# Four attention layers on eight cores: VectorE takes the maximum first, and the third layer's scores in two rounded passes

## The chip, the cores and the metric

The kernel runs on all 8 NeuronCores of one Trainium2 chip, as one program without communication between the cores. Each core has five engines with a queue of instructions each, which wait for one another by semaphores: TensorE (matmuls, written to the eight banks of PSUM), VectorE, ScalarE, GpSimd, and SyncE, which issues most DMAs. The metric is the device time of the slowest core in microseconds (us).

## The reference

Two images of 32 x 32 tokens with 768 channels go through four attention layers, each `x = x + layer(_gn(x))`, with a group norm without weights ahead. All have 12 heads of width 64; softmax is over the keys. Cut to its core:

```python
# layer 0: 7x7 neighbourhood attention, 4 key/value heads shared by 12 query heads, no bias
# layer 1: dense attention with relative positions
attn = jnp.einsum('bqc,bkc->bqk', q * scale, k)
attn = attn + rel_h[:, :, :, :, None] + rel_w[:, :, :, None, :]      # from q and two tables
out = jnp.einsum('bqk,bkc->bqc', jax.nn.softmax(attn, axis=-1), v)
out = out @ proj_w.T + proj_b
# layer 2: the same without relative positions
scores = jnp.einsum('bhnd,bhmd->bhnm', q, k) * scale
out = jnp.einsum('bhnm,bhmd->bhnd', jax.nn.softmax(scores, axis=-1), v)
# layer 3: as layer 1, with other tables
```

Everything is float32.

## The kernel before, in words

Cores 0 to 3 work on the first image and 4 to 7 on the second. Each core computes the first three layers for its whole image (1024 tokens), and the last layer for its own quarter of the queries (256 tokens) against all keys. "First" to "fourth" layer below are `u.layer` 0 to 3; `kind` is 0 for the first, 1 for the second and third, 2 for the fourth.

Numbers are kept near float32 by splitting: ScalarE rounds a tensor to a "high" part of type float32r, the rest is rounded to a "low" part by VectorE or GpSimd, and a product is made of three matmuls, high x high, low x high and high x low, added in PSUM. This holds for projections (L412 to L414), scores (L589 to L591) and the output projection (L665 to L667). In the values product (L631) the high and low parts of the values stand side by side in the stationary operand, so high and low probabilities make two matmuls.

A head's queries have 128 rows: 64 of the query, and 64 more that hold the relative terms (second and fourth layer), the mask (first) or zeros (third, by a memset on GpSimd, L1224). The keys' 64 lower rows (`ma[D:P]`) hold a one-hot pattern of rows and columns, written once at the start (L1002), and the lower rows of the keys' low part (`ml[D:P]`) hold zeros. So the third layer multiplies 64 rows by zeros.

A tile is 128 queries of a head against its keys: 96 tiles in each of the first three layers, 24 in the fourth. In the dense layers a tile has 1024 keys. Step s of a layer's loop does the following, each engine in this order:

- TensorE: `fill(s)`, the next head pair's keys and values (projections into one bank, `pjb`, and transposes of the values, L470), a few matmuls a step; `score(s)`; `turn` of tile s - 2 (s - 4 in the first layer), eight transposes of its probabilities into `ptb`; in every second step `values` for two tiles.
- ScalarE: the copy of a finished output group (`out_read`), fill, the rounding of the queries, the high part of the turned tile, the exponential of tile s with its sum (L875).
- VectorE: the reciprocal of the last tile's sum (`invert(s - 1)`, L1117), the second half of the output addition (`out_add`, L1136, every fourth tile, every second in the fourth layer), the fill's part (the keys' low part, `k_read`, L1050, and the values' low part, `v_read`, L1058), the negated maximum of tile s (`reduce(s)`, L1112), the low part of the turned tile (L1125).
- GpSimd: the tile times its reciprocal (L1244), and low parts of weights and queries.

The order in each queue is fixed by the program; nothing is scheduled at run time. TensorE's waits that matter here: `fill` waits for `v_done` (the values' low part) before it reuses `pjb` for the keys, for `k_low` (the keys' low part) before the second half of the keys and before the next pair's values, `turn` waits for `scaled` and `low_done`, and `score(s)` waits for the exponential of tile s - 2 (s - 1 in the fourth layer, s - 4 in the first). The fill of a head pair lasts sixteen steps in the second and third layer: projections in steps 0 to 5 and 8 to 13, transposes of the values in steps 6 and 7, nothing in 14 and 15. In the fourth layer it lasts four steps, projections in all and transposes in the last. The last pair of a layer has no successor to fill in.

Of the kernel before, what the change touches and what calls it, by code (L numbers as in the profile page):

```python
# [39 lines left out]
REL = (False, True, False, True)  # L40
KV = (KV_PAIRS0, PAIRS, PAIRS)
# [74 lines left out]
def by_kind(local, dense, quarter):  # L116
# [13 lines left out]
    "rel_zero": (0, 0, 1, 0),  # L130
# [78 lines left out]
def build(nc, xT_in, wq_in, wk_in, wv_in, wo_in, params_in, rel_in, rel_own_in,  # L209
          onehot_in, mask_in, ident_in, ind_in, indT_in, own_in, x_mid, out):  # L210
    with ExitStack() as ctx:
# [114 lines left out]
        def _(sp):  # L326
# [18 lines left out]
            for u in units:  # L345
                for place, (what, n) in enumerate(blocks(u.layer)):
# [8 lines left out]
                    if REL[u.layer] and place == 2:  # L355
                        sp.wait_ge(S["xn_ready"], u.at("xn_ready", CH))
                        if u.kind == 1:
                            sp.dma_start(probs[0:D, 0:2, :].rearrange("p a b -> p (a b)"), rel_in).then_inc(S["rel_in"], 16)
                        else:
                            sp.dma_start(probs[0:D, 0:2, :].rearrange("p a b -> p (a b)"), rel_own_in) \  # L360
                                .then_inc(S["rel_in"], 16)
# [10 lines left out]
        def _(pe):  # L372
# [33 lines left out]
            def unit(u):  # L406
# [165 lines left out]
                def score(g):  # L572
# [3 lines left out]
                    if place == 0:  # L576
                        pe.wait_ge(S["s_low"], u.at("s_low", part + 1))
                    if t == 0:
                        pe.wait_ge(S["k_low"], u.at("k_low", 4 * (kv // 2) + 3 + kv % 2))
# [5 lines left out]
                    for at in range(0, P * len(tiles), HALF):  # L585
                        wide = min(HALF, P * len(tiles) - at)
                        keys = slice(tiles[0] * P + at, tiles[0] * P + at + wide)
                        psum = bank[:, at:at + wide]
                        pe.matmul(psum, q_high, ma[:, kv % 3, keys], start=True, stop=False)  # L589
                        pe.matmul(psum, q_low, ma[:, kv % 3, keys], start=False, stop=False)  # L590
                        mm = pe.matmul(psum, q_high, ml[:, kv % 3, keys], start=False, stop=True)  # L591
# [104 lines left out]
        def _(act):  # L696
# [31 lines left out]
            def unit(u):  # L728
# [7 lines left out]
                def q_read(i, n, bank, cols):  # L736
                    act.wait_ge(S["q_ps"], u.at("q_ps", i + 1))
                    act.activation(x[0:D, n, 0, cols], bank, ACT.Identity, bias=bq8[0:D, n:n + 1],
# [47 lines left out]
                else:  # L786
# [28 lines left out]
                    elif kind:  # L815
                        act.wait_ge(S["rel_zero"], u.at("rel_zero", 1))
                    else:
                        act.wait_ge(S["mask_in"], u.at("mask_in", 16))
# [113 lines left out]
        def _(dve):  # L932
# [81 lines left out]
            def unit(u):  # L1014
# [25 lines left out]
                def q_read(i, n, bank, cols):  # L1040
                    dve.wait_ge(S["bq_ready"], u.at("bq_ready", 1))
                    dve.wait_ge(S["q_ps"], u.at("q_ps", i + 1))
                    dve.tensor_scalar(x[0:D, n, 1, cols], bank, SCALE, bq8[D:P, n:n + 1],
                                      ALU.mult, ALU.add).then_inc(S["q_dve"], 1)

                def k_read(n, h, e, bank):
# [3 lines left out]
                    dve.scalar_tensor_tensor(ml[0:D, head % 3, cols], bank[e * D:(e + 1) * D, :],  # L1050
# [14 lines left out]
                if kind == 2:  # L1065
# [4 lines left out]
                    for g in range(2):  # L1070
                        v_read(0, g, setup_bank(g))
                    for g in range(OWN_ROWS):
# [72 lines left out]
                for s in range(u.last_steps() + 1):  # L1145
                    if kind < 2 and 0 <= s - (u.tiles + VALUE[kind] - 2) < 2:
                        pair_low(s - (u.tiles + VALUE[kind] - 2))
                    if 1 <= s <= u.tiles:
# [4 lines left out]
                    if s < u.tiles:  # L1153
                        reduce(s)
# [48 lines left out]
        def _(pool):  # L1203
# [9 lines left out]
            def unit(u):  # L1213
# [4 lines left out]
                if kind == 1 and not REL[u.layer]:  # L1218
                    pool.wait_ge(S["xn_ready"], u.at("xn_ready", CH))
                    for slot in range(2):  # L1220
                        pool.wait_ge(S[f"stored{slot}"], u.at(f"stored{slot}", 0))
                    for place in range(splits - 2, splits):
                        pool.wait_ge(S[f"w_low{place % 2}"], u.at(f"w_low{place % 2}", place // 2 + 1))
                    pool.memset(heads[D:P], 0.0).then_inc(S["rel_zero"], 1)  # L1224
                    pool.wait_ge(S["rel_zero"], u.at("rel_zero", 1))
# [136 lines left out]
```

## Time and profile before

| what | us |
|---|---|
| median of 3 runs | 1774.32 |
| lowest and highest | 1773.35, 1774.36 |
| the profiled execution | 1772.6 |
| its span on the slowest core (core 7) | 1770.8 |
| spans of the eight cores | 1762.8 to 1770.8 |
| TensorE busy | 1622.5 (92%) |
| VectorE busy | 1037.1 (59%) |
| ScalarE busy | 926.0 (52%) |
| GpSimd busy | 556.2 (31%) |

The profile is of one execution. In its rows PE is TensorE's matmuls and PEld its weight loads, DVE is VectorE, ACT is ScalarE, POOL is GpSimd and SP is SyncE. Matmuls are pipelined: the time shown for one is longer than its distance to the next, so distances of starts are what a step costs. The granted clock (PEclk) is a share of 2.4 GHz: 1.00 is that level, 0.50 is 1.2 GHz.

The chain of work that ended last lies on TensorE for 73% of the span, on VectorE for 11% and on ScalarE for 7%.

### The profile page before, as it was taken

To read this page: it belongs to the slowest core of one execution; us is meant where nothing else is said; L and a number is where in the kernel's file an instruction comes from. 1 tells how busy PE (TensorE), PEld (TensorE's weight loads), DVE (VectorE), ACT (ScalarE), POOL (GpSimd) and SP (SyncE) were. 2 spreads that over 40 slices of the span, in tenths; PEclk is the share of its full clock that TensorE was granted. 3 is DMA by queue.
4 is the path that set the end of the run, shared out by engine and by line. 5 is a ranking of instruction groups with operands and counts; after the bars stand their busy time and mean duration, and the time that the engine had idled before them with its cause. 6 is when DMAs were issued, how large, how long until landed. Compare 5 with 4: busy or idle time off the path is not lost.

```text
span 1770.8 us, 23969 instructions; the slowest of 8 cores (1762.8 to 1770.8 us)
## 1 busy us (share of the span) xinstructions
PE 1622.5 (92%) x9116; PEld 1361.3 (77%) x9116; DVE 1037.1 (59%) x1768; ACT 926.0 (52%) x1703; POOL 556.2 (31%) x483
## 2 busy tenths in 40 slices
PE   1898877979999999999997999999999999799997
PEld 1677776856378888888875878888888887578886
DVE  4227777442456667667865237666676774735553
ACT  1237776122366666667832246666666761345552
POOL 0135452211033343334421253333433422233321
PEclk9999999989999999999998999999999999889999
DMA  3410000411000000000023110000000002110001
GB/s 110 107 45 1 1 1 33 157 54 36 9 19 10 10 19 10 10 10 1 1 100 114 36 36 16 12 10 10 19 10 1 1 34 101 48 54 28 28 10 54
DMA packets 20913, 60.57 MB, mean 34 GB/s; under 512 B 2912, under 2 KB 3936, under 8 KB 20672
## 3 DMA queue, kind: packets, MB, share of 16 engines
q1 hardware_dynamic: 17648, 51.44, 9.7%
q10 hardware_dynamic: 3152, 7.61, 1.1%
q8 instruction: 73, 1.20, 0.3%
q14 instruction: 40, 0.33, 0.1%
HBM read 51.96 MB, written 7.08 MB: 33 GB/s over the span
## 4 chain that ended last, share of the span: by engine, by line
PE 73%; DVE 11%; ACT 7%; issue 5%; DMA 3%; POOL 1%; SPq 0%; ACTq 0%; DVEq 0%
PE pvb L631 11%; PE ptb L606 9%; PE pjb L412 5%; PE scb L589 5%; PE scb L591 5%; PE scb L590 5%; PE pjb L413 4%; PE pjb L414 4%; PE scb L412 3%; DVE negmax L1112 3%; PE scb L413 3%; PE scb L414 3%; ACT probs L875 3%; PE scb L665 3%; PE scb L666 2%
## 5 line engine op out<-in xcount | busy, mean ns | idle before, releaser
L1244 POOL TENSOR_SCALAR probs<-probs,rinv 128x1024 f32<-128x1024 f32 (+2 forms) x312 | 296.3, 950 | 607.1 <-DVE rinv L1117 606.9
L1112 DVE TENSOR_REDUCE negmax<-scb 128x1 f32<-128x1024 f32 (+2 forms) x312 | 312.8, 1003 | 192.8 <-PE scb L591 190.5
L868 ACT ACTIVATE high<-ptb 128x512 fp32r<-128x512 f32 (+2 forms) x528 | 279.5, 572 | 222.0 <-PE ptb L606 220.4
L1125 DVE TENSOR_TENSOR low<-ptb,high 128x512 fp32r<-128x512 f32 (+2 forms) x528 | 326.3, 651 | 19.8 <-ACT high L868 18.2
L875 ACT ACTIVATE probs<-scb,negmax 128x1024 f32<-128x1024 f32 (+2 forms) x312 | 295.3, 946 | 68.6 <-DVE negmax L1112 67.1
L1207 POOL TENSOR_TENSOR wlow<-wraw,whigh 128x768 fp32r<-128x768 f32 x82 | 150.9, 1840 | 517.5 <-ACT whigh L720 517.3
L606 PE MATMUL ptb<-ident,probs 128*128 128x128 f32 x1992 | 274.8, 276 | 25.1 <-DVE low L1125 25.1
L606 PEld LDWEIGHTS ptb<-ident,probs 128*128 128x128 f32 x1992 | 233.6, 141 | 68.3 <-issue 23.0
L631 PE MATMUL pvb<-high,vop 128*128 128x256 f32 (+1 forms) x1032 | 266.0, 294 | 18.6 <-DVE x L1136 10.4
L631 PE MATMUL pvb<-low,vop 128*128 128x256 f32 (+1 forms) x1032 | 255.0, 284 | 0.0
L589 PE MATMUL scb<-ma,sa 128*128 128x512 f32 (+2 forms) x528 | 211.6, 401 | 5.5 <-ACT probs L875 5.3
L631 PEld LDWEIGHTS pvb<-high,vop 128*128 128x128 f32 x1032 | 198.6, 192 | 23.3 <-issue 17.9
L591 PE MATMUL scb<-ml,sa 128*128 128x512 f32 (+2 forms) x528 | 202.3, 383 | 0.0
L590 PE MATMUL scb<-ma,sl 128*128 128x512 f32 (+2 forms) x528 | 201.5, 382 | 0.0
L631 PEld LDWEIGHTS pvb<-low,vop 128*128 128x128 f32 x1032 | 199.5, 193 | 0.0
L412 PE MATMUL pjb<-xh,whigh 128*128 128x512 f32 x348 | 146.2, 420 | 10.2 <-issue 6.1
L413 PE MATMUL pjb<-xl,whigh 128*128 128x512 f32 x348 | 139.0, 399 | 0.0
L414 PE MATMUL pjb<-xh,wlow 128*128 128x512 f32 x348 | 138.5, 398 | 0.0
L720 ACT ACTIVATE whigh<-wraw 128x768 fp32r<-128x768 f32 x82 | 68.9, 840 | 114.7 <-PE scb L667 76.9
L412 PE MATMUL scb<-xh,whigh 128*128 128x512 f32 x276 | 113.2, 410 | 9.5 <-DVE xl L987 5.9
L1237 POOL TENSOR_TENSOR sl<-x,sa 128x512 fp32r<-128x512 f32 (+1 forms) x84 | 101.2, 1209 | 61.7 <-ACT sa L828 61.7
L589 PEld LDWEIGHTS scb<-ma,sa 128*128 128x128 f32 x528 | 101.2, 192 | 22.6 <-issue 5.7
(135 smaller groups left out, 2399.0 us busy)
## 6 DMA issues: line engine op xcount, KB each, us to landing
wraw<-wq_in SPq DMA_DIRECT2D x24, 384.0 KB, 3.3
wraw<-wo_in SPq DMA_DIRECT2D x24, 384.0 KB, 4.0
wraw<-wk_in SPq DMA_DIRECT2D x20, 384.0 KB, 3.2
wraw<-wv_in SPq DMA_DIRECT2D x20, 384.0 KB, 3.2
x_mid<-x ACTq DMA_DIRECT2D x12, 512.0 KB, 4.9
probs<-x_mid SPq DMA_DIRECT2D x12, 512.0 KB, 3.8
x<-xT_in SPq DMA_DIRECT2D x6, 512.0 KB, 11.1
x<-mask_in SPq DMA_DIRECT2D x1, 3072.0 KB, 21.5
```

The lines of the kernel that those rows point to most:

```text
L412: pe.matmul(bank, w_high, xh[:, c, cols], start=(c == 0), stop=False)
L413: pe.matmul(bank, w_high, xl[:, c, cols], start=False, stop=False)
L589: pe.matmul(psum, q_high, ma[:, kv % 3, keys], start=True, stop=False)
L590: pe.matmul(psum, q_low, ma[:, kv % 3, keys], start=False, stop=False)
L591: mm = pe.matmul(psum, q_high, ml[:, kv % 3, keys], start=False, stop=True)
L606: mm = pe.transpose(bank_of(kind, g, b, slice(at, at + P)), prob[:, i * P:(i + 1) * P], ident[:])
L631: mm = pe.matmul(pvb[:, 0, col + both[0] * P:col + (both[-1] + 1) * P], vop[:, kv // 2 % 2, kt, kv % 2].rearrange("p a d -> p (a d)"), src ...
L868: act.activation(split_of(high, kind, g, cols), bank_of(kind, g, b, cols), ACT.Copy).then_inc(S["high_done"], 1)
L875: act.activation(prob_of(kind, g, t), score_of(kind, g, t), ACT.Exp, bias=negmax[:, g % COLS:g % COLS + 1], accum_out=rsum[:, g % COLS:g % ...
L1112: dve.tensor_reduce(negmax[:, g % COLS:g % COLS + 1], score_of(kind, g, t), AX.X, ALU.max, negate=True).then_inc(S["max_done"], 1)
L1125: dve.tensor_tensor(split_of(low, kind, g, cols), bank_of(kind, g, b, cols), split_of(high, kind, g, cols).bitcast(F32), ALU.subtract) \
L1244: pool.tensor_scalar(prob, prob, rinv[:, g % COLS:g % COLS + 1], 1.0, ALU.mult, ALU.mult) \
```

## The change

Two things are changed.

The first concerns the third layer only (`BARE`). Its queries' lower 64 rows now hold the query once more instead of zeros, and the keys' lower 64 rows hold the keys' low part instead of the one-hot pattern. So the matmul of the high queries with `ma` adds high x high and high x low, and that of the low queries adds low x high and low x low: two matmuls instead of three. The memset of zeros goes; ScalarE and VectorE write each query twice; the one-hot pattern is loaded again before the fourth layer and cast into `ma` by three VectorE instructions.

The second concerns all layers: on VectorE the maximum of tile s stands at the head of the step.

```diff
+BARE = (False, False, True, False)
...
-    "rel_zero": (0, 0, 1, 0),
+    "onehot_in": (0, 0, 0, 16), "onehot_back": (0, 0, 0, 3),
...
                         sp.wait_ge(S["xn_ready"], u.at("xn_ready", CH))
+                        if BARE[u.layer - 1]:
+                            sp.dma_start(probs[D:P, 0, :], onehot_in).then_inc(S["onehot_in"], 16)
...
+                    if g == 0 and RAISED["onehot_back"][u.layer]:
+                        pe.wait_ge(S["onehot_back"], u.at("onehot_back", 3))
...
+                        if BARE[u.layer]:
+                            pe.matmul(psum, q_high, ma[:, kv % 3, keys], start=True, stop=False)
+                            mm = pe.matmul(psum, q_low, ma[:, kv % 3, keys], start=False, stop=True)
+                            continue
                         pe.matmul(psum, q_high, ma[:, kv % 3, keys], start=True, stop=False)
                         pe.matmul(psum, q_low, ma[:, kv % 3, keys], start=False, stop=False)
                         mm = pe.matmul(psum, q_high, ml[:, kv % 3, keys], start=False, stop=True)
...
                     act.wait_ge(S["q_ps"], u.at("q_ps", i + 1))
+                    if BARE[u.layer]:
+                        act.activation(x[D:P, n, 0, cols], bank, ACT.Identity, bias=bq8[0:D, n:n + 1], scale=SCALE)
...
                     dve.wait_ge(S["q_ps"], u.at("q_ps", i + 1))
+                    if BARE[u.layer]:
+                        dve.tensor_scalar(x[D:P, n, 1, cols], bank, SCALE, bq8[D:P, n:n + 1], ALU.mult, ALU.add)
...
-                    dve.scalar_tensor_tensor(ml[0:D, head % 3, cols], bank[e * D:(e + 1) * D, :],
+                    low_part = ma[D:P, head % 3, cols] if BARE[u.layer] else ml[0:D, head % 3, cols]
+                    dve.scalar_tensor_tensor(low_part, bank[e * D:(e + 1) * D, :],
...
                         v_read(0, g, setup_bank(g))
+                    dve.wait_ge(S["onehot_in"], u.at("onehot_in", 16))
+                    for i in range(3):
+                        dve.tensor_copy(ma[D:P, i, :], probs[D:P, 0, :]).then_inc(S["onehot_back"], 1)
...
+                    if s < u.tiles:
+                        reduce(s)
                     if 1 <= s <= u.tiles:
                         invert(s - 1)
                     if u.out_of(s - 1) is not None:
                         out_add(u.out_of(s - 1))
                     fill(s)
-                    if s < u.tiles:
-                        reduce(s)
                     if 0 <= s - TURN[kind] < u.tiles:
                         low_parts(s - TURN[kind])
...
-                    pool.memset(heads[D:P], 0.0).then_inc(S["rel_zero"], 1)
-                    pool.wait_ge(S["rel_zero"], u.at("rel_zero", 1))
```

How VectorE's queue reads in step 7 of a head pair in the second layer before; `vop` are the values, `negmax` the maximum, `rinv` the reciprocal, `x` the output, `low` the low part of the turned tile:

```order
L1117 RECIPROCAL rinv<-rsum 128x1 [waits exp_done]
L1136 TENSOR_TENSOR x<-pvb,x 64x512 [waits o_act]
L1058 TENSOR_TENSOR vop<-pjb,vop 128x8x64 [waits v_high]
L1112 TENSOR_REDUCE negmax<-scb 128x1 [waits score_ps]
L1125 TENSOR_TENSOR low<-ptb,high 128x512 [waits high_done] x2
```

The same step in the changed kernel, whose lines have other numbers:

```order
L1128 TENSOR_REDUCE negmax<-scb 128x1 [waits score_ps]
L1133 RECIPROCAL rinv<-rsum 128x1 [waits exp_done]
L1152 TENSOR_TENSOR x<-pvb,x 64x512 [waits o_act]
L1071 TENSOR_TENSOR vop<-pjb,vop 128x8x64 [waits v_high]
L1141 TENSOR_TENSOR low<-ptb,high 128x512 [waits high_done] x2
```

The maximum, with its wait for the scores, moved from behind the values' low part to the head of the step.

The last step of a head pair in the fourth layer before, on VectorE; `ml` is the keys' low part:

```order
L1117 RECIPROCAL rinv<-rsum 128x1 [waits exp_done]
L1050 SCALAR_TENSOR_TENSOR ml<-pjb,par,ma 64x512 [waits k_high] x2
L1058 TENSOR_TENSOR vop<-scb,vop 128x8x64 [waits v_high] x2
L1112 TENSOR_REDUCE negmax<-scb 128x1 [waits score_ps]
L1125 TENSOR_TENSOR low<-ptb,high 128x512 [waits high_done] x2
```

And in the changed kernel:

```order
L1128 TENSOR_REDUCE negmax<-scb 128x1 [waits score_ps]
L1133 RECIPROCAL rinv<-rsum 128x1 [waits exp_done]
L1063 SCALAR_TENSOR_TENSOR ml<-pjb,par,ma 64x512 [waits k_high] x2
L1071 TENSOR_TENSOR vop<-scb,vop 128x8x64 [waits v_high] x2
L1141 TENSOR_TENSOR low<-ptb,high 128x512 [waits high_done] x2
```

Here the keys' low part, too, moved behind the maximum.

## Rows read from the trace of the kernel before

**Rows 1.** Stretches, each layer's loop: us, busy of five engines (instructions), clock, DMA
```profile
125.00:300.00 175.00, 146.41 (x960) 130.46 (x958) 125.56 (x317) 126.98 (x345) 84.25 (x121) 0.96 0.02 5
498.00:905.00 407.00, 399.14 (x2512) 350.31 (x2511) 288.86 (x442) 274.77 (x486) 152.77 (x127) 1.00 0.04 12
1047.00:1454.00 407.00, 399.11 (x2513) 350.54 (x2512) 288.57 (x441) 274.71 (x486) 152.78 (x127) 1.00 0.04 12
1577.00:1752.00 175.00, 165.89 (x921) 143.24 (x920) 88.74 (x138) 94.26 (x166) 48.06 (x41) 0.98 0.06 19
```

**Rows 2.** Timeline, scores in the third layer: start, us, engine, instruction [idle before]
```profile
1116.74 0.39 PE L589 MATMUL scb<-ma,sa 128*128 128x512 f32 x1
...
1118.11 1.03 PE L606 MATMUL ptb<-ident,probs 128*128 128x128 f32 x8
1118.31 1.23 DVE L1112 TENSOR_REDUCE negmax<-scb 128x1 f32<-128x1024 f32 x1 [2.72 <-PE scb L591]
```

**Rows 3.** Timeline rows of TensorE behind two idles, and stretches behind the second
```profile
894.73 1.16 PE L606 MATMUL ptb<-ident,probs 128*128 128x128 f32 x8 [1.78 <-DVE low L1125]
...
1042.75 0.47 PE L412 MATMUL pjb<-xh,whigh 128*128 128x512 f32 x1 [2.04 <-issue]
...
1043.00:1045.00 2.00, 2.00 (x7) 1.53 (x7) 0.00 (x0) 0.26 (x1) 2.00 (x2) 0.57 0.62 194
1045.00:1047.00 2.00, 2.00 (x7) 1.57 (x6) 0.00 (x0) 0.00 (x0) 1.32 (x2) 0.58 0.01 3
```

**Rows 4.** The line of the one-hot casts at the start
```profile
L1002 DVE CAST ma<-probs x3: 689/691/691, 14.8 to 16.0; 64x1024 fp32r<-64x1024 f32 x3
```

**Rows 5.** Timeline, step 7 of a head pair in the third layer
```profile
1143.38 0.69 DVE L1136 TENSOR_TENSOR x<-pvb,x 64x512 f32<-64x512 f32 x1 [0.32 <-ACT x L838]
1143.73 1.03 PE L606 MATMUL ptb<-ident,probs 128*128 128x128 f32 x8
1144.11 0.69 DVE L1058 TENSOR_TENSOR vop<-pjb,vop 128x512 fp32r<-128x512 f32 x1
...
1144.72 1.21 DVE L1112 TENSOR_REDUCE negmax<-scb 128x1 f32<-128x1024 f32 x1
1144.86 0.50 PE L412 MATMUL pjb<-xh,whigh 128*128 128x512 f32 x1
```

**Rows 6.** Timeline, steps 13 and 14 of the same head pair
```profile
1171.14 1.53 DVE L1050 SCALAR_TENSOR_TENSOR ml<-pjb,par,ma 64x512 fp32r<-64x512 f32 x2 [2.08 <-ACT ma L747]
1171.59 1.03 PE L606 MATMUL ptb<-ident,probs 128*128 128x128 f32 x8
...
1174.67 1.16 PE L606 MATMUL ptb<-ident,probs 128*128 128x128 f32 x8 [0.68 <-DVE low L1125]
...
1175.59 0.36 PE L631 MATMUL pvb<-high,vop 128*128 128x256 f32 x1
```

**Rows 7.** Timeline, last step of a head pair in the fourth layer
```profile
1626.36 1.04 PE L606 MATMUL ptb<-ident,probs 128*128 128x128 f32 x8
...
1627.15 0.47 PE L412 MATMUL pjb<-xh,whigh 128*128 128x512 f32 x1
```

**Rows 8.** Timeline, two of the last sixteen steps of the third layer
```profile
1408.84 1.03 PE L606 MATMUL ptb<-ident,probs 128*128 128x128 f32 x8
...
1411.09 1.08 PE L606 MATMUL ptb<-ident,probs 128*128 128x128 f32 x8
...
1411.68 0.16 DVE L1117 RECIPROCAL rinv<-rsum 128x1 f32<-128x1 f32 x1 [0.23 <-ACT probs L875]
...
1411.94 1.12 POOL L1244 TENSOR_SCALAR probs<-probs,rinv 128x1024 f32<-128x1024 f32 x1 [2.94 <-DVE rinv L1117]
...
1415.31 0.49 PE L606 MATMUL ptb<-ident,probs 128*128 128x128 f32 x3
```

**Rows 9.** Timeline, two places of the first layer's loop
```profile
203.81 0.58 ACT L875 ACTIVATE probs<-scb,negmax 128x384 f32<-128x384 f32 x1 [1.00 <-DVE negmax L1112]
...
209.23 0.52 PE L606 MATMUL ptb<-ident,probs 128*128 128x128 f32 x3 [1.19 <-DVE low L1125]
```

More of the change, by code:

```diff
@@ L814, in unit @@
                         act.wait_ge(S["relw_done"], u.at("relw_done", SIDE))
-                    elif kind:
-                        act.wait_ge(S["rel_zero"], u.at("rel_zero", 1))
-                    else:
+                    elif kind == 0:
                         act.wait_ge(S["mask_in"], u.at("mask_in", 16))
@@ L1217, in unit @@
                     split_low(u, place)
[L1218 to L1223, printed above, removed]
-                    pool.memset(heads[D:P], 0.0).then_inc(S["rel_zero"], 1)
-                    pool.wait_ge(S["rel_zero"], u.at("rel_zero", 1))
                 if kind < 2:
```

## The prediction

> **What bounds the kernel now.** I read the granted clocks of the cores first (all eight within 0.5% in span, so one core can stand for the chip), then the busy time by stretch, one stretch for each layer's attention loop [rows 1]. The reader is to see TensorE busy for 399 of 407 us in the second and in the third layer and for 166 of 175 in the fourth, and only for 146 of 175 in the first, where VectorE and ScalarE (126 and 127 us) are nearly as busy. So a matmul removed from the third layer counts in full unless something else turns late, and a new lateness of VectorE costs nothing only as long as TensorE does not wait for it. The other view is therefore the timeline, read step by step: what TensorE issues next after a tile's scores, and which VectorE instruction releases it.
>
> I measure from E, the start of a step's transposes, which is where its scores end. The maximum starts 0.20 us behind E (1118.11 and 1118.31) [rows 2]. On VectorE each instruction starts about 0.08 before the end that is shown for the one ahead, so a maximum of 1.21 counts 1.14 and a reciprocal of 0.16 counts 0.08.
>
> **The two rounded passes.** A tile's six score matmuls take 1118.11 - 1116.74 = 1.37 us, 0.228 each [rows 2]. Two of six go in 96 tiles: 192 x 0.228 = 43.8 us, or 7.3 us for the sixteen steps of a head pair. The low keys are written by the same instruction to other partitions. The doubled reads of the query projection (12 on ScalarE, 12 on VectorE) lie beside projections that keep TensorE full. The memset that goes from GpSimd released nobody: the idle of 2.04 us at 1042.75 [rows 3] is ended by the values' low part on VectorE. The three casts before the fourth layer took 0.69 us each at the start [rows 4]; they stand ahead of VectorE's bias rows, which are shorter than TensorE's, so the lag is caught up: 0, at most 3 x 0.69 = 2.1.
> The Trainium skill ("TensorE: Matmul & The Clock Gate", section "Back-to-back issue gap") gives N / 2.4 + 2.5 ns for one isolated matmul, 216 ns at 512 columns; by it the saving would be 192 x 0.216 = 41.5 us. The row's 0.228 holds here, since each matmul has its own weight load.
>
> **The maximum first.** On VectorE the maximum of step s now stands ahead of everything else of the step: the reciprocal of s-1, the output addition, the low keys and the low part of the values. All of these wait until step s's scores are done. Four places follow in the second layer, where the scores keep three passes.
> (a) Step 7 of a head pair. TensorE transposes the second half of the values, makes scores, transposes (E = 1143.73) and then starts the next projection at 1144.86, because the low part of the values (1144.11, 0.69 us) had been made ahead of the maximum [rows 5]. Now it comes behind: 0.20, maximum 1.14, reciprocal 0.08, output addition 0.73, low part 0.69, hand over 0.1 = E + 2.93 instead of E + 1.13: +1.8.
> (b) Step 10: the first low keys (1.53 us [rows 6]) end at E + 0.20 + 1.14 + 0.08 + 1.53 + 0.1 = 3.05; TensorE comes at 2.8 (transposes 0.79 [rows 7], values 2.0, which is 1415.31 - 1411.09 less transposes and scores [rows 8]): +0.25.
> (c) Step 13: the low keys push the low part of the turned tile back; the next transposes start at E + 3.7 instead of 3.08 and end at 4.7 instead of 4.0 (1171.59, 1174.67, 1175.59) [rows 6]: +0.7.
> (d) Step 5: the transposes of step 6 need the scaled tile: 0.20 + 1.14 + 0.26 from reciprocal to scale (1411.68 to 1411.94) + 1.12 [rows 8] + about 0.25 for the weight load = E + 3.0; TensorE is ready at 0.79 + 0.4 for half as many transposes + 1.4 = 2.6: +0.35.
> Together 3.1 x 5 pairs that have a next pair = +15.5. In the last sixteen steps nothing is filled in. There transposes start at E + 2.25 now (1408.84, 1411.09), and the reciprocal stood at 1411.68 only because it belongs to the step after [rows 8]; by (d) they start at 3.0, and by the low part at about as much, so two steps take 6.47 + 0.85: 8 x 0.85 = +6.8. Second layer +22.3.
>
> Third layer: the same, but in (c) and (d) TensorE comes 0.46 earlier and waits 0.46 longer: 7.3 - 3.1 - 0.9 = 3.3 saved per pair, 16.4 in five; the last sixteen steps lose 8 x (0.85 - 0.46) = 3.1. Third layer -13.3, of 43.8.
>
> Fourth layer: TensorE goes from the transposes at 1626.36 to the next projection at 1627.15, which needs all low keys of the pair [rows 7]; these (1.53) come behind the maximum now, E + 3.05 instead of E + 0.79: +2.25, in four pairs +9.0. After the last pair TensorE waits for the exponential and this comes 1 us sooner: -1. Together +8.
>
> First layer: here the chain maximum, exponential, reciprocal, next maximum goes around both engines, with the output addition in it: ScalarE idles 1.00 us for a maximum at 203.81, TensorE 1.19 us for a low part at 209.23 [rows 9]. TensorE idles 175 - 146.4 = 28.6 us, 1.2 per four tiles. With the maximum first the exponential no longer waits for the output addition; what is left is that the values wait for the addition, now behind a maximum, which I take at 0.4 per four tiles. 0.8 x 18 groups without filling = 14, and half of what the clock lost (0.04 x 175 = 7) = 3.5: -18. Bounds: 0, and all of it, -35.
>
> **The clock.** Two idles of 2.04 us behind transposes (1042.75 is one) were followed by the lower level, 0.57 and 0.58 in the next two stretches of 2 us, so 3.4 us at 1.2 instead of 2.4 GHz, 1.7 us lost; an idle of 1.78 at 894.73 was followed by none, the clock there reads 1.00 [rows 1, 3]. The fourteen hand-overs (five, five, four) now idle 2.1 to 2.25. I take half of them to be followed by a fall: 7 x 1.7 = 11.9. The 1.9 of (c) in the third layer: 5 x 0.3 x 1.7 = 2.5. Together +14.4; bounds 0 and 19 x 1.7 = 32.
>
> **Sum**, against the profiled execution's own 1772.6 us (span 1770.8, 1.8 around it): -18 + 22.3 - 13.3 + 8 + 14.4 = +13.4, 1786.0. The median of the runs is 1.7 above it: 1787.7.
>
> **Rivals.**
> The clock holds. Idles of 2.1 are little above the 1.78 that cost nothing. Then the clock's 14.4 fall away: 1773.3, no change, and with any more than my gain in the first layer the change is not slower; that decides from about six falls down. For it: the 1.78. Against it: both 2.04s fell. 20%.
> Every hand-over loses the clock: + 32 - 14.4 = 1805. For it: two of two above 2 us. 12%.
> The first layer gains all of its idle and clock, 35 instead of 18, while the rest stands: 1771; with a clock that holds too, 1756. For it: all of its idles are put down to VectorE. Against it: ScalarE and VectorE have 127 us of work in 175, in chains. 8%.
> VectorE's lateness costs nothing and the passes count in full: 1774.3 - 43.8 - 18 = 1712. For it: VectorE has 118 us of idle in the third layer. Against it: that idle is before the maximum, and what waits behind the maximum can't use it. 5%. The Trainium skill (same page, section "Architectural detail: the array is 16x 32x32, not 1x 128x128") says that VectorE's queue is strictly first in, first out; by it this rival falls, and the timeline of before shows no instruction of VectorE out of the program's order.
> That the change does not do what it says is excluded by the order: four score matmuls stand where six stood.
>
> **How the numbers follow.** My forecast (1779 to 1799) has 55%, the rivals 20, 12, 8 and 5. The likeliest is 1788. The range reaches down to the held clock with some gain more, 1767, and up to the falls at every hand-over, 1805. A measurement of this kernel tells 0.2%, 3.5 us, from no change. Faster: 5 + 8 + a quarter of the 20, and 1 of my own case: 19%. Within 0.2%: 10%. Slower: 71%.
>
> **What would show it.** The second layer's loop (407 us) should be 22 us longer and the third's 13 shorter, both before the clock, which adds up to 8 and 16 there. Before the projection of step 8 TensorE should idle 2.1 us in both, released by the low part of the values; in the fourth layer 2.25, released by the low keys. The stretches of the last sixteen steps (6.47 per two) should read 7.3 and 6.8. The first layer's loop should be shorter by 18, with an idle TensorE released by the output addition. I am wrong if the idles at step 8 stay at 0.3, if the first layer gains more than 27 or less than 5, or if the granted clock of the second and third layer stays at 1.00.

## The result and the profile after

The changed kernel takes 1787.8 us (median of 4 runs, 1786.7 to 1789.0) against 1773.8 us before on the same chip: ratio 1.0084, 95% interval 1.0066 to 1.0101. It is slower by 0.8%, although it makes 192 matmuls fewer. The forecast of 1788 is met, but partly because errors of both signs cancel, as is shown below. Ratios compare runs in which no die of the chip was slowed; where a pair of cores still ran at a lower clock, stages are read on the other cores, called undisturbed below.

I read the busy time by stretch first. The stretches are bounded by places that every version has: TensorE's wait of about 8.17 us for a layer's norm, the start of the next projection behind an idle of 2.04, and the end. So they are: setup and first layer, setup of the second, second layer, setup of the third, third layer, fourth layer and end. Columns: stretch, length, busy us and instructions of TensorE, its weight loads, VectorE, ScalarE and GpSimd, then the granted clock, DMA share and GB/s. Before, on core 7, the slowest of its execution:

```profile
0.00:362.68 362.68, 279.74 (x1553) 237.71 (x1553) 202.32 (x454) 174.64 (x404) 116.31 (x142) 0.97 0.19 57
362.68:493.40 130.72, 124.12 (x449) 73.83 (x449) 47.51 (x70) 39.50 (x67) 14.79 (x9) 0.90 0.10 30
493.40:962.88 469.48, 453.46 (x2752) 393.86 (x2752) 319.94 (x493) 285.12 (x498) 167.57 (x136) 0.99 0.09 28
962.88:1042.75 79.87, 74.22 (x321) 60.43 (x321) 21.30 (x38) 24.09 (x35) 25.21 (x10) 0.92 0.12 38
1042.75:1512.19 469.44, 453.38 (x2753) 393.87 (x2753) 319.98 (x493) 285.26 (x498) 167.54 (x136) 0.99 0.07 21
1512.19:1770.80 258.61, 237.53 (x1292) 201.62 (x1292) 126.07 (x220) 117.39 (x203) 64.79 (x52) 0.94 0.13 38
```

After, on core 2, the slowest of its execution:

```profile
0.00:342.49 342.49, 272.83 (x1552) 234.08 (x1552) 196.68 (x454) 173.04 (x404) 116.32 (x142) 0.98 0.20 60
342.49:470.62 128.13, 122.33 (x448) 72.21 (x449) 47.55 (x70) 39.45 (x67) 14.76 (x9) 0.91 0.10 31
470.62:965.93 495.31, 462.52 (x2752) 397.95 (x2753) 312.01 (x493) 283.57 (x498) 167.25 (x136) 0.98 0.08 27
965.93:1044.61 78.68, 73.12 (x321) 59.42 (x321) 30.36 (x50) 32.22 (x47) 14.79 (x9) 0.94 0.12 39
1044.61:1512.03 467.42, 425.11 (x2560) 366.31 (x2561) 311.98 (x493) 282.78 (x498) 166.98 (x136) 0.97 0.07 21
1512.03:1786.20 274.17, 243.38 (x1292) 204.61 (x1292) 126.03 (x223) 116.78 (x203) 65.01 (x52) 0.92 0.13 37
```

First layer -20.2, setups -2.6 and -1.2, second layer +25.8, third -2.0, fourth +15.6: +15.4 in the span. The third layer has 192 matmuls fewer (2560 for 2753, less one record) and saves 2 us. TensorE's idle time there (length less busy) went from 16.1 to 42.3 us, and its clock fell from 0.99 to 0.97.

Where the idle stands is seen in the timeline. The hand-over at step 7 of the second layer (columns: start, length, engine, line, operation, out<-in, idle before and what ended it), to be held against [rows 5]; the maximum is L1128 now, the reciprocal L1133, the output addition L1152, the values' low part L1071:

```profile
575.21 1.03 PE L616 MATMUL ptb<-ident,probs 128*128 128x128 f32 x8
575.41 1.22 DVE L1128 TENSOR_REDUCE negmax<-scb 128x1 f32<-128x1024 f32 x1 [1.66 <-PE scb L601]
576.55 0.15 DVE L1133 RECIPROCAL rinv<-rsum 128x1 f32<-128x1 f32 x1
576.74 0.69 DVE L1152 TENSOR_TENSOR x<-pvb,x 64x512 f32<-64x512 f32 x1
577.46 0.69 DVE L1071 TENSOR_TENSOR vop<-pjb,vop 128x512 fp32r<-128x512 f32 x1
578.21 0.50 PE L416 MATMUL pjb<-xh,whigh 128*128 128x512 f32 x1 [1.96 <-DVE vop L1071]
```

The projection starts at E + 3.00 (578.21 - 575.21), E being the start of the transposes; four VectorE instructions stand in a row between. VectorE had idled 1.66 us ahead of the maximum: it had time, but not for work that was queued behind. The same place in the fourth layer, against [rows 7]:

```profile
1630.56 1.04 PE L616 MATMUL ptb<-ident,probs 128*128 128x128 f32 x8
1630.76 1.23 DVE L1128 TENSOR_REDUCE negmax<-scb 128x1 f32<-128x1024 f32 x1 [5.12 <-PE scb L601]
1631.90 0.15 DVE L1133 RECIPROCAL rinv<-rsum 128x1 f32<-128x1 f32 x1
1632.09 0.43 DVE L1152 TENSOR_TENSOR x<-pvb,x 64x256 f32<-64x256 f32 x1
1632.55 1.53 DVE L1063 SCALAR_TENSOR_TENSOR ml<-pjb,par,ma 64x512 fp32r<-64x512 f32 x2
1634.13 0.79 PE L416 MATMUL pjb<-xh,whigh 128*128 128x512 f32 x1 [2.54 <-DVE ml L1063]
```

Here it is E + 3.57 instead of E + 0.79. And step 13 in the second and the third layer, where [rows 6] had an idle of 0.68:

```profile
610.62 1.16 PE L616 MATMUL ptb<-ident,probs 128*128 128x128 f32 x8 [1.37 <-DVE low L1141]
1242.81 1.16 PE L616 MATMUL ptb<-ident,probs 128*128 128x128 f32 x8 [1.97 <-DVE low L1141]
```

The clock behind one hand-over that lost it (578.21) and one that did not (727.41, the same idle of 1.96); the number behind the five engines is the granted clock:

```profile
579.00:581.00 2.00, 2.00 (x7) 1.58 (x6) 0.34 (x1) 0.00 (x0) 0.00 (x0) 0.56 0.00 0
581.00:583.00 2.00, 2.00 (x9) 1.52 (x8) 0.15 (x1) 0.00 (x0) 0.00 (x0) 0.59 0.00 0
...
727.00:729.00 2.00, 1.59 (x7) 1.33 (x8) 1.55 (x3) 0.23 (x2) 0.13 (x1) 1.00 0.00 0
729.00:731.00 2.00, 2.00 (x14) 1.71 (x13) 0.52 (x1) 0.08 (x1) 0.00 (x0) 1.00 0.00 0
```

The five starts of the projection in the second layer are 503.55, 578.21, 652.81, 727.41 and 800.41: three distances of 74.6 us, each with a fall in it, and one of 73.0 without. One fall costs 1.6 us of the 1.7 that 3.4 us at 1.2 GHz would cost, and a head pair without one costs 73.0 against 70.0 before (525.53 to 595.52).

In the first layer the values' matmuls wait for the output addition, as was forecast:

```profile
225.67 0.69 DVE L1152 TENSOR_TENSOR x<-pvb,x 64x512 f32<-64x512 f32 x1
226.46 0.35 PE L641 MATMUL pvb<-high,vop 128*128 128x256 f32 x1 [0.59 <-issue]
```

The addition ends at 226.36 and the matmul starts at 226.46. The profile names no releaser for this one (`issue`); that it is the addition goes by the times, and by the wait for `o_dve` in the program.

But they waited for it before the change too. What went is another wait. Groups of instructions between 125 and 300 us, before and after (busy us, mean ns of one, then the idle before them and what ended it):

```profile
L875 ACT ACTIVATE probs<-scb,negmax 128x384 f32<-128x384 f32 (+1 forms) x96 | 53.3, 555 | 37.7 <-DVE negmax L1112 36.6 <-PE ptb L606 1.1
L606 PE MATMUL ptb<-ident,probs 128*128 128x128 f32 x264 | 46.8, 282 | 13.5 <-DVE low L1125 13.5
L631 PE MATMUL pvb<-high,vop 128*128 128x256 f32 (+1 forms) x168 | 44.5, 296 | 13.9 <-DVE x L1136 10.4 <-issue 3.5
...
L885 ACT ACTIVATE probs<-scb,negmax 128x384 f32<-128x384 f32 (+1 forms) x94 | 52.2, 555 | 12.5 <-DVE negmax L1128 12.0
L616 PE MATMUL ptb<-ident,probs 128*128 128x128 f32 x264 | 45.4, 276 | 3.0 <-DVE low L1141 2.1
L641 PE MATMUL pvb<-high,vop 128*128 128x256 f32 (+1 forms) x168 | 43.1, 289 | 14.7 <-DVE x L1152 11.7 <-issue 3.1
```

ScalarE's exponential waits 12.0 us for the maximum instead of 36.6, and TensorE's transposes 3.0 instead of 13.5, while the values wait 14.7 us, about as long as the 13.9 before.

### The profile page after: what moved, and what is told of

It reads as the page before. It is cut to its first block, busy times and chain, and to the rows that moved or that the text cites. A ratio compares the mean times of both kernels' runs of the same rounds, so it can differ in the third digit from the quotient of the medians.

```text
span 1786.2 us, 23609 instructions; the slowest of 8 cores (1778.4 to 1786.2 us)
## 1 busy us (share of the span) xinstructions
PE 1599.3 (90%) x8924; PEld 1334.6 (75%) x8924; DVE 1024.6 (57%) x1783; ACT 927.8 (52%) x1715; POOL 545.1 (31%) x482
## 4 chain that ended last, share of the span: by engine, by line
PE 77%; DVE 13%; issue 3%; DMA 3%; ACT 2%; POOL 2%; SPq 0%; DVEq 0%; ACTq 0%
PE pvb L641 13%; PE ptb L616 10%; PE pjb L416 5%; PE pjb L418 5%; PE pjb L417 5%; DVE negmax L1128 4%; PE scb L599 3%; PE scb L601 3%; PE scb L600 3%; PE scb L416 3%; PE scb L417 3%; PE scb L418 3%; PE scb L675 3%; PE scb L676 2%; PE scb L677 2%
## 5 line engine op out<-in xcount | busy, mean ns | idle before, releaser
L1128 DVE TENSOR_REDUCE negmax<-scb 128x1 f32<-128x1024 f32 (+2 forms) x312 | 313.6, 1005 | 391.0 <-PE scb L601 270.2
L641 PE MATMUL pvb<-high,vop 128*128 128x256 f32 (+1 forms) x1032 | 268.2, 296 | 19.5 <-DVE x L1152 11.7
L416 PE MATMUL pjb<-xh,whigh 128*128 128x512 f32 x348 | 150.6, 433 | 37.9 <-DVE vop L1071 19.6
L418 PE MATMUL pjb<-xh,wlow 128*128 128x512 f32 x348 | 142.1, 408 | 0.0
L599 PE MATMUL scb<-ma,sa 128*128 128x512 f32 (+2 forms) x336 | 134.9, 401 | 4.2 <-ACT probs L885 4.0
L601 PE MATMUL scb<-ml,sa 128*128 128x512 f32 (+2 forms) x336 | 127.7, 380 | 0.0
L600 PE MATMUL scb<-ma,sl 128*128 128x512 f32 (+2 forms) x336 | 127.1, 378 | 0.0
L417 PE MATMUL scb<-xl,whigh 128*128 128x512 f32 x276 | 110.5, 400 | 0.0
L416 PEld LDWEIGHTS pjb<-xh,whigh 128*128 128x128 f32 x348 | 68.4, 197 | 56.2 <-DVE vop L1071 22.0
## 6 DMA issues: line engine op xcount, KB each, us to landing
x<-mask_in SPq DMA_DIRECT2D x1, 3072.0 KB, 20.7
```

The costliest lines, as they stand in the source:

```text
L416: pe.matmul(bank, w_high, xh[:, c, cols], start=(c == 0), stop=False)
L417: pe.matmul(bank, w_high, xl[:, c, cols], start=False, stop=False)
L418: return pe.matmul(bank, w_low, xh[:, c, cols], start=False, stop=(c == CH - 1))
L641: mm = pe.matmul(pvb[:, 0, col + both[0] * P:col + (both[-1] + 1) * P], vop[:, kv // 2 % 2, kt, kv % 2].rearrange("p a d -> p (a d)"), src ...
L1128: dve.tensor_reduce(negmax[:, g % COLS:g % COLS + 1], score_of(kind, g, t), AX.X, ALU.max, negate=True).then_inc(S["max_done"], 1)
```

## The experiments

Each run stands beside the kernel before on its own chip. Stages are compared by the stretches above: first (start to the first norm wait; it differs by some us from core to core, so its median over the cores is given: 361.9 before, 342.3 after), second, third, and fourth (its loop alone, from the end of its query projections to the first matmul of the last projection: median 192.9 before, 208.0 after).

**Passes alone.** The old order of VectorE:

```
-                    if s < u.tiles:
-                        reduce(s)
                     if 1 <= s <= u.tiles:
                         invert(s - 1)
...
                     fill(s)
+                    if s < u.tiles:
+                        reduce(s)
```

> The changed kernel with VectorE's old order (reciprocal, output addition, low parts of the next pair, then the maximum): the two rounded passes alone. Theory, what stands behind the maximum costs the time, the passes do not: the second, first and fourth layer run as before; the third saves 43.8 us less what its small waits grow by, 0.46 at step 13 of five pairs (2.3) and at most 0.46 in each of the last sixteen steps' eight pairs of steps (3.7): 38 to 41.5 us, so 1732 to 1736. Rival, with two passes VectorE and ScalarE bound the third layer however the maximum stands: no more than the 28 us by which the changed kernel's third layer is shorter than its second (467.4 against 495.3), so 1746 or above.

Measured 1743.4, ratio 0.9825 (0.9808 to 0.9843), 30.5 us less. The first layer stands as before (361.9); the median over the cores is 1.4 us less in the second and 2.5 less in the fourth (190.4). The third:

```profile
1043.99:1485.91 441.92, 412.19 (x2560) 357.21 (x2560) 319.80 (x493) 285.00 (x498) 167.43 (x136) 0.99 0.07 22
```

27.5 us less, not 38 to 41.5: my expectation was wrong, and the rival's figure (no more than 28) was the nearer one. TensorE's idle grew from 16.1 to 29.7 us. Its timeline at step 13 and in the last sixteen steps:

```profile
1162.28 1.39 ACT L759 ACTIVATE ma<-pjb,par 64x512 fp32r<-64x512 f32 x2 [1.56 <-PE pjb L418]
1163.00 1.53 DVE L1063 SCALAR_TENSOR_TENSOR ma<-pjb,par,ma 64x512 fp32r<-64x512 f32 x2 [2.08 <-ACT ma L759]
1163.70 0.85 ACT L730 ACTIVATE whigh<-wraw 128x768 fp32r<-128x768 f32 x1
1164.56 1.22 DVE L1128 TENSOR_REDUCE negmax<-scb 128x1 f32<-128x1024 f32 x1
1164.57 1.08 ACT L878 ACTIVATE high<-ptb 128x512 fp32r<-128x512 f32 x2
1165.70 1.28 DVE L1141 TENSOR_TENSOR low<-ptb,high 128x512 fp32r<-128x512 f32 x2
1166.53 0.41 PE L616 MATMUL ptb<-ident,probs 128*128 128x128 f32 x2 [1.57 <-DVE low L1141]
...
1366.92 1.16 PE L616 MATMUL ptb<-ident,probs 128*128 128x128 f32 x8 [0.84 <-DVE low L1141]
1372.94 1.16 PE L616 MATMUL ptb<-ident,probs 128*128 128x128 f32 x8 [0.20 <-DVE low L1141]
```

The idle at step 13 grew by 0.9, not by 0.46, since the tile's own scores and the next tile's both come ahead of it and both are shorter; another 0.9 us is lost before the projection of step 8, where TensorE now idles 0.97 us (at 1203.57) for the values' low part and idled 0.1 before [rows 5]. A head pair takes 64.6 us instead of 70.0: 5.4 of the 7.3. And in the last sixteen steps the transposes wait for the low part, 0.84 and 0.20 above: two steps take 6.3 instead of 6.5 us, so 1.9 of their 7.3 is saved, and 0.5 of it is lost again behind the last tile. The eighty steps before give 26.1 (the first, at the loop's start, give a little less than a pair's share): 26.1 + 1.9 - 0.5 = 27.5.

**Maximum first alone.** The kernel before with

```
+                    if s < u.tiles:
+                        reduce(s)
                     if 1 <= s <= u.tiles:
                         invert(s - 1)
...
                     fill(s)
-                    if s < u.tiles:
-                        reduce(s)
```

> The kernel before with only VectorE's order changed (maximum, reciprocal, output addition, low parts of the next pair), three passes everywhere. Theory: the third layer now costs what the second does in the changed kernel, +25.8, and the rest is as in the changed kernel (-20 to -23, +25.8, +15.3): 1816 to 1819; so the passes are worth some 29 us with the maximum first, because TensorE arrives earlier at the same waits. Rival, the two edits are independent and the passes are worth 41 or more in either order: 1829 or above.

Measured 1819.6, ratio 1.0261 (1.0243 to 1.0280).

```profile
475.00:970.55 495.55, 462.77 (x2752) 397.94 (x2753) 312.13 (x493) 283.85 (x498) 167.58 (x136) 0.98 0.08 27
1049.26:1543.52 494.26, 461.49 (x2753) 396.97 (x2753) 312.26 (x493) 283.98 (x498) 167.60 (x136) 0.98 0.06 20
```

The third layer costs what the second does, as expected, and the time is where the theory had it (1816 to 1819), not the rival's 1829. The order costs the third layer 24.8 us with three passes (494.3 against 469.4) and 25.5 with two (467.4 against 441.9); the passes are worth 26.8 and 27.5 on these cores, 29.7 and 27.6 by the medians of eight. So the two edits nearly add up (-30.5 and +45.7 give +15.2, where both together give +13.9), as the rival said, but with passes worth 27 to 30 and not 41. That the passes lose much of their worth is not the maximum's doing.

That the two figures are so near is in part chance, as they are made up of different things. With the old order the 16 us that the passes lose are waits alone; outside the wait for the norm the clock falls once in the stretch in either kernel. With the maximum first the waits take only some 10: a head pair without a fall takes 67.1 instead of 73.0 us and two of the last steps 6.73 instead of 7.20, 33 us in all. Another 6 go to the clock, which on the cores read falls eight times with two passes and four times with three.

**Maximum first in the first layer alone,** with the two passes:

```
-                    if s < u.tiles:
+                    if s < u.tiles and kind == 0:
                         reduce(s)
...
                     fill(s)
+                    if s < u.tiles and kind:
+                        reduce(s)
```

> Two passes in the third layer, the maximum first in the first layer alone, the old order in the other three. Theory: the first layer keeps its 20 to 23 us, the third saves 38 to 41.5, no hand-over waits: 1709 to 1716, below both kernels. Rival, the first layer's gain was a matter of where the clock fell there: 1725 to 1735.

Measured 1726.5, ratio 0.9730 (0.9713 to 0.9747), 47 us faster than before and 61 faster than the changed kernel. The first layer has 342.5 (median over the cores), as the changed kernel has; the second (469.6), the third (441.9) and the fourth (190.3) have what the passes alone have, within 2 us. The miss of 11 us against my 1709 to 1716 is the passes' miss again. The time lies in the rival's range, 1725 to 1735, but what the rival says did not happen: the first layer keeps its 19.5 us.

**The low parts of the next pair ahead of the maximum,** reciprocal and output addition behind it, in all layers:

```
+                    fill(s)
                     if s < u.tiles:
                         reduce(s)
...
-                    fill(s)
```

> The changed kernel with the low parts of the next pair ahead of the maximum again, and the reciprocal and the output addition left behind it, in all layers. Theory, the hand-overs are what costs: TensorE's idles of 1.96 before step 8, and of 1.94 to 2.54 in the fourth layer, go back to 0.3 or nothing, the low keys no longer push step 13 back, and the clock's falls there go with them. What is left is the last sixteen steps, about +5 in the second and in the third layer. 1773.8 - 20 + 5 - 36 = 1723, at 1718 to 1730. Rival, the reciprocal and the output addition behind the maximum cost as much as the low parts do (the chain scores, exponential, scale): 1745 to 1760.

Measured 1743.4, ratio 0.9826 (0.9807 to 0.9844).

```profile
477.27:951.77 474.50, 452.26 (x2752) 392.03 (x2753) 312.00 (x493) 285.48 (x498) 167.24 (x136) 0.99 0.08 28
1031.64:1483.05 451.41, 417.05 (x2561) 359.13 (x2561) 311.00 (x493) 284.66 (x498) 166.96 (x136) 0.98 0.07 22
```

The waits at the hand-overs are gone in all three layers, with the falls behind them: second layer +5.0 where +5 was expected, fourth +0 against the kernel before (192.9). The time is above the expected 1718 to 1730, mainly because the passes had been set at some 41 us there. The third layer is 9.5 us above the passes alone. Of that 3.5 are the last sixteen steps, and a row at step 13 tells of most of the rest:

```profile
1221.81 1.09 PE L616 MATMUL ptb<-ident,probs 128*128 128x128 f32 x8 [2.17 <-POOL probs L1252]
```

At step 13 the reciprocal stands behind the low keys and the maximum, so GpSimd scales the tile late, and TensorE waits 2.17 for that, 0.6 more than with the passes alone. Two of the five idles of this length were followed by a fall on this core, 3 us together. So the rival was right of this one step, the theory of the hand-overs. The first layer keeps its gain (344.8, median over the cores).

**The same low parts between the maximum and the rest:**

```
                     if s < u.tiles:
                         reduce(s)
+                    fill(s)
...
-                    fill(s)
```

> The changed kernel with the low parts of the next pair ahead of the reciprocal and the output addition, still behind the maximum. Theory, each hand-over waits for exactly what stands ahead of its low part: the idles of 1.96 before step 8 become 1.96 - 0.08 - 0.73 = 1.15, those of 2.53 in the fourth layer 2.53 - 0.08 - 0.46 = 2.0; 10 x 0.81 + 3 x 0.54 = 9.7 us less. At step 13 the reciprocal now stands behind 1.53 of low keys, so the scaled tile comes later: 10 x 0.5 to 0.8 = 5 to 8 more. If idles of 1.15 are not followed by the lower clock, some 8 falls of 1.65 go as well: 1787.8 - 9.7 + 6.5 - 13 = 1771 (1766 to 1776). Rival, the clock falls behind any idle at these places: 1784 or above, with falls behind step 8 still in the records.

Ratio 1.0068 (1.0011 to 1.0125), above the expected range of 1766 to 1776 in every run (1778.4 the lowest). The hand-overs behave as the theory says: 1.04 where 1.15 was expected, 1.88 in the fourth layer where 2.0 was, and no fall behind the 1.04, so the rival's reason is gone too. Core 3, hand-over at 578.22:

```profile
578.00:580.00 2.00, 1.78 (x8) 1.48 (x9) 1.94 (x5) 0.95 (x2) 1.13 (x1) 1.00 0.00 0
580.00:582.00 2.00, 2.00 (x15) 1.75 (x14) 1.00 (x2) 0.28 (x1) 0.00 (x0) 1.00 0.00 0
```

Part of what was gained there was given back at step 13, whose idles grew from 1.37 and 1.97 to 1.90 and 2.49, released by the scaled tile; the longer idle I had priced, not that the falls would now stand behind it. On the core read here the second layer has 490.0 (495.3 in the changed kernel) and the third 461.4 (467.4).

**Which neighbour held the maximum in the first layer.** Two versions of the first layer alone, passes in the third, old order elsewhere: maximum behind the reciprocal and ahead of the rest, and maximum ahead of the reciprocal alone.

```
-                    if s < u.tiles:
-                        reduce(s)
                     if 1 <= s <= u.tiles:
                         invert(s - 1)
+                    if s < u.tiles and kind == 0:
+                        reduce(s)
                     if u.out_of(s - 1) is not None:
                         out_add(u.out_of(s - 1))
                     fill(s)
+                    if s < u.tiles and kind:
+                        reduce(s)
```

> Compared with the run in which the first layer alone has the maximum first (1726.5) and the one in which no layer has (1743.4): here, in the first layer, the maximum stands ahead of the output addition and the low parts of the next pair, but behind the reciprocal. Theory A, the output addition in the chain held the exponential: all of the 17 us stay, 1725 to 1730. Theory B, the reciprocal, which waits for the end of the exponential before, held the maximum: the gain is lost, 1738 to 1744.

```
-                    if s < u.tiles:
-                        reduce(s)
-                    if 1 <= s <= u.tiles:
+                    if 1 <= s <= u.tiles and kind:
                         invert(s - 1)
...
                     fill(s)
+                    if s < u.tiles:
+                        reduce(s)
+                    if 1 <= s <= u.tiles and kind == 0:
+                        invert(s - 1)
```

> The counterpart: in the first layer the maximum stands behind the output addition and the low parts of the next pair, and ahead of the reciprocal alone. Theory A (the output addition held the exponential): 1738 to 1744. Theory B (the reciprocal's wait for the exponential held the maximum): 1725 to 1730.

The ratios are 0.9772 (0.9662 to 0.9882) and 0.9725 (0.9610 to 0.9841), too wide to choose by. On the cores undisturbed in it the first stretch has 344.9 (median of six) and 348.9 (of eight), against 342.5 with the maximum ahead of everything and 362.0 with it behind everything. So neither theory holds: each half of the move brings 13 to 17 of the 19.5 us. Cores of one run differ by 5 us and more there, so which half brings more is not shown. It is enough that the maximum does not stand behind both the reciprocal and the output addition.

**The second low keys of a pair behind the tile's low parts,** beside the version with 1726.5:

```
-                        if f.k[h][-1] == j:
+                        if f.k[h][-1] == j and late == (kind == 1 and h == 1):
...
                     if 0 <= s - TURN[kind] < u.tiles:
                         low_parts(s - TURN[kind])
+                    fill(s, late=True)
```

> The first layer with the maximum first, the old order elsewhere, two passes in the third layer, and in the second and third layer the second low keys of a pair (two of 0.76 us, step 13) behind the tile's low parts instead of ahead of the maximum. In the records TensorE idles 0.67 at that step of the second layer and 1.57 in the third, released by the tile's low part. Theory, it is the 1.53 us of low keys that holds this low part: both idles go to 0.3 or less, 5 x 0.5 + 5 x 1.3 = 9 us less than 1726.5, 1715 to 1720. Rival, the scaled tile is as late as the low part, so the idle stays above 1 in the third layer: 1722 to 1727.

Ratio 0.9780 (0.9608 to 0.9951); the lowest time is 1732.6, above both ranges. By the medians of the undisturbed cores the second layer has 469.7, no gain, and the third 447.8, 6 us worse. Core 0, step 13 in the third layer:

```profile
1135.87 1.39 ACT L759 ACTIVATE ma<-pjb,par 64x512 fp32r<-64x512 f32 x2 [1.56 <-PE pjb L418]
1136.79 1.23 DVE L1128 TENSOR_REDUCE negmax<-scb 128x1 f32<-128x1024 f32 x1 [2.28 <-PE scb L597]
1137.29 0.84 ACT L730 ACTIVATE whigh<-wraw 128x768 fp32r<-128x768 f32 x1
1138.16 1.08 ACT L878 ACTIVATE high<-ptb 128x512 fp32r<-128x512 f32 x2
1138.79 1.29 DVE L1141 TENSOR_TENSOR low<-ptb,high 128x512 fp32r<-128x512 f32 x2 [0.78 <-ACT high L878]
```

VectorE had its maximum done and then idled 0.78 for ScalarE, which had the high keys (1.39) and a weight's high part (0.84) ahead of the tile's. The release reads "low part" in either case; the last cause is one engine further on. The idle fell only to 1.08, and the low keys now stand ahead of the next tile's maximum (1141.87) instead. The theory falls. How much the weight's high part costs there was not tried.

## Why the forecast came out, point by point

The sum was -18 + 22.3 - 13.3 + 8 + 14.4 = +13.4; the profiled span says +15.4.

- **First layer, -18.** Measured -20.2 in its stretch: TensorE's idle time fell by 13.3 us (82.9 to 69.7), where 14 was forecast, and its busy time by 6.9 with the same matmuls, as it ran less at 1.2 GHz, where 3.5 was forecast. The two setups behind it gave 3.8 more, 2.9 of it busy time of the same matmuls: in all 6 us more than forecast. The idle left is the one named, for the output addition, but its size was off: 14.7 us in twenty idles, 0.7 each and not 0.4, and nearly as much stood there before. The idle for the low part gave 10.5 of the 13.3; where the rest comes from is not shown. That the 14 came out so near is therefore in part luck.
- **The passes, 43.8 us of matmuls.** From tile to tile the starts move up by 0.45 to 0.46 us, as forecast from 0.228 each. In busy time they are 453.4 - 412.2 = 41.2 us (before, and the passes alone), 0.215 each. The Trainium skill ("TensorE: Matmul & The Clock Gate", section "Back-to-back issue gap") gives 216 ns at 512 columns for an isolated matmul. The busy time agrees with it; the starts, which set the time, are 0.228 apart.
- **(a) step 7 to 8, +1.8.** Measured +1.87 (rows above: 3.00 instead of 1.13 behind E; forecast 2.93). The idle is 1.96, for 2.1; before the change it was 0.1 [rows 5], not the 0.3 that the prediction names.
- **(b) step 10, +0.25.** Measured +0.33, by the steps' starts relative to the projection.
- **(c) step 13, +0.7.** Measured +0.71.
- **(d) step 5, +0.35.** This term was mis-sized: +0.1 in the second layer (two steps take 7.43 instead of 7.32). TensorE and the scaled tile come at nearly the same time, and the term had been set from a difference of two estimates.
- **The last sixteen steps, +6.8 and +3.1.** Two steps take 7.20 in the second layer (forecast 7.3) against 6.5, and 6.73 in the third (forecast 6.8): +5.5 and +1.7.
- **Second layer +22.3 before the clock:** 14.9 in five pairs (3.0 each, which is (a) to (d) together), 5.5 in the last sixteen steps and 0.3 behind them, 20.7. **Third layer -13.3:** a pair without a fall takes 67.1 (on core 0; 68.67 with one and 70.20 with two on core 2) instead of 70.0, so -2.9 each where -3.3 was forecast; with the +1.7, -12.8.
- **Fourth layer, +8.** The size was off. The first hand-over is +2.18, for +2.25; the other three are +2.78, since an output addition (0.43 at 1632.09) stands between maximum and low keys, which (a) had counted and this term forgot. And the gain of 1 behind the last pair did not come: one wait for the exponential shortened from 3.3 to 2.1 us, waits of 0.5 each came at two others. +10.5.
- **Clock, +14.4.** Mis-sized by more than any other term. Falls behind 11 of 14 hand-overs on the profiled core where half was taken, and behind 3 of 5 idles of (c) where 0.3 was taken. What the stretches of the three layers have beyond the terms above is 5.1, 10.8 and 5.1 us; put down to the clock, that is 21.0. It is a remainder, so the sum below closes by itself, but a count bears it out: outside the waits for the norms these stretches have some 15 falls more than before, and 1.5 to 1.6 us each is 22 to 24 us.

Together -24.0 + 20.7 - 12.8 + 10.5 + 21.0 = +15.4. The clock's 6.6 too little and the fourth layer's 2.5 too little stand against the first layer's and the setups' 6.0 and the second's 1.6 too much. That the total came within 2 us is in part luck: it also goes by the slowest core, which had 14 falls behind the idles named, where a core has 12 on the average. The mechanism is shown: the run with the low parts ahead of the maximum takes the hand-overs away and with them the fourth layer's loss and all but 5 us of the second's. The rival of the held clock falls by the rows at 579; that of every hand-over by the row at 729 and by the twelve falls of a core, on the average, where that rival has 19. The rival in which the first layer gains 35 falls by the 20.2. The rival in which VectorE's lateness costs nothing falls by the hand-overs, whose instructions start one after the other in the program's order although VectorE idled just ahead. The Trainium skill ("TensorE: Matmul & The Clock Gate", section "Architectural detail: the array is 16x 32x32, not 1x 128x128") calls VectorE's queue strictly first in, first out; the rows of VectorE from 575.41 to 577.46 agree, as they stand in the program's order.

One thing the sum had too high without showing it in the total: by its own terms the passes are worth 22.3 + 13.3 = 35.6 us beside the maximum first, and the profile says 33.5 before the clock and 27.8 with it (25.8 + 2.0). And the single run showed that without the move the passes are worth 27.5, not 43.8 less a little.

## What to carry to other kernels

On an in-order engine, an instruction that waits late should not stand ahead of one whose input is ready and for which another engine waits: moving the maximum up cost 1.9 to 2.8 us at each of the fourteen places where TensorE took up a projection as soon as a low part was there, though VectorE was idle 40% of the time. The same move pays where the loop is a chain through that engine (here the first layer), so set the order by stage: the maximum first in that layer alone took 1726.5, less than either kernel. Price a matmul saved by the wait that comes behind it: of 43.8 us of matmuls 27.5 were time. Before an instruction is moved away from a wait, look one engine further than the releaser that the profile names.

## What the runs showed of the hardware

The lower clock follows some idles of TensorE and not others of the same length, and at the places of this table it follows longer ones more often. Counted in the granted clock of all cores of the changed kernel, and of the six undisturbed cores of the run with the low parts between maximum and rest:

| idle before, us | place | followed by 1.2 GHz |
|---|---|---|
| 1.04 | hand-overs, low parts between | 0 of 60 |
| 1.37 | step 13, second layer | 0 of 40 |
| 1.88 and 1.90 | fourth layer and step 13, low parts between | 10 of 24, 13 of 30 |
| 1.96 and 1.97 | hand-overs and step 13, changed kernel | 51 of 80, 24 of 40 |
| 2.49 and 2.54 | step 13, low parts between; fourth layer, changed kernel | 27 of 30, 21 of 24 |

In the attention loops of the second to fourth layer each fall has the same length, 3.4 us, and costs 1.5 to 1.6. I had taken one half for all idles about 2 us long, from three rows; that none of the 40 of 1.37 is followed by one, and 48 of the 54 near 2.5 are, I had not expected to see as a steady rise. But length is not all. In the changed kernel the idle of 2.05 behind the last tiles of the second and third layer is followed by a fall in 4 cases of 16 and that of 1.94 at the first hand-over of the fourth layer in 2 of 8, while the waits of 2.06 and 1.92 for the exponential late in the fourth layer have 14 of 16. What else decides is open. That the same idle at the same step of the program loses the clock on one core and keeps it on another is one reason why the cores of one run differ: in the changed kernel's second layer the four cores with one fall more take some 1.5 us longer than the other four.
